# Loading each pair of samples with four DMAs over 128 partitions instead of eight over 32

**Profiler page.** The page is one execution under the profiler, slowest core; times in us unless marked ns, Lnnn a source line. Parts: engine busy times, 40 slices in busy tenths (PEclk is TensorE's granted clock), DMA queues, the critical chain, the costliest instruction groups (busy, mean ns, idle before and its releaser), DMA issues.

```text
span 833.2 us, 17872 instructions
## 1 busy us (share of the span) xinstructions
PE 808.3 (97%) x3572; PEld 668.5 (80%) x3573; DVE 449.6 (54%) x466; ACT 280.6 (34%) x515; POOL 27.4 (3%) x61
## 2 busy tenths in 40 slices
PE   3899999999999999999999999999999999999996
PEld 2688888888888888888888888888888888888885
DVE  5756676466665434676663466665443344344432
ACT  2423334342433223333432333333332332232232
POOL 3000000000000000000000000000000000000000
PEclk9899999999999999999999999999999999999999
DMA  4544443444433324444332434433332232233232
GB/s 140 167 125 134 144 140 85 121 123 147 123 104 101 88 72 126 130 142 126 110 101 81 121 122 142 134 102 91 97 100 67 76 101 79 72 101 90 74 88 76
DMA packets 74271, 90.87 MB, mean 109 GB/s; under 512 B 13844, under 2 KB 65044, under 8 KB 74260
## 3 DMA queue, kind: packets, MB, share of 16 engines
q1 hardware_dynamic: 64020, 57.19, 22.3%
q10 hardware_dynamic: 10240, 33.56, 15.3%
HBM read 57.15 MB, written 33.55 MB: 109 GB/s over the span
## 4 chain that ended last, share of the span: by engine, by line
PE 96%; DMA 1%; DVE 1%; issue 1%; SPq 1%; ACTq 0%; POOL 0%; POOLq 0%; ACT 0%; DVEq 0%
PE z_ps L431 14%; PE first_ps L431 14%; PE z_ps L430 14%; PE first_ps L430 14%; PE z_ps L433 14%; PE first_ps L433 13%; PE y_ps L445 4%; PE y_ps L446 4%; PE y_ps L444 4%; DMA w_nat<-in_L_cond_weight_dram 1%; SPq L343 0%; DMA slot_row<-table_i 0%; DMA ids_i<-in_itok_B_dram 0%; PE first_ps L411 0%; ACTq L192 0%
## 5 line engine op out<-in xcount | busy, mean ns | idle before, releaser
L430 PE MATMUL z_ps<-w_hi,xt_hi 128*128 (+1 forms) x528 | 205.5, 389 | 0.0
L431 PE MATMUL z_ps<-w_lo,xt_hi 128*128 (+1 forms) x528 | 205.4, 389 | 0.0
L430 PE MATMUL first_ps<-w_hi,xt_hi 128*128 x528 | 205.4, 389 | 0.0
L431 PE MATMUL first_ps<-w_lo,xt_hi 128*128 x528 | 205.4, 389 | 0.0
L433 PE MATMUL z_ps<-w_hi,xt_lo 128*128 (+1 forms) x512 | 199.2, 389 | 0.0
L433 PE MATMUL first_ps<-w_hi,xt_lo 128*128 x480 | 186.7, 389 | 0.0
L715 DVE STREAM_TRANSPOSE x_turned<-x_in 128x1024 f32<-128x1024 f32 x67 | 143.6, 2143 | 23.9 <-issue 19.5
L524 ACT ACTIVATE xt_hi<-x_turned 128x1024 fp32r<-128x1024 f32 x67 | 71.1, 1061 | 227.7 <-DVE x_turned L715 227.7
L724 DVE TENSOR_TENSOR xt_lo<-x_turned,xt_hi 128x1024 fp32r<-128x1024 f32 x62 | 76.1, 1228 | 77.8 <-ACT xt_hi L524 77.8
L430 PEld LDWEIGHTS z_ps<-w_hi,xt_hi 128*128 128x128 f32 x528 | 99.2, 188 | 20.9
L430 PEld LDWEIGHTS first_ps<-w_hi,xt_hi 128*128 128x128 f32 x528 | 99.1, 188 | 20.8
(11 more groups left out here) (119 smaller groups left out, 444.0 us busy)
## 6 DMA issues: line engine op xcount, KB each, us to landing
x_in<-in_x_dram SPq DMA_DIRECT2D x544, 64.0 KB, 2.0
out_dram<-y ACTq DMA_DIRECT2D x128, 256.0 KB, 3.1
w_nat<-in_L_cond_weight_dram SPq DMA_DIRECT2D x128, 128.0 KB
w_nat<-in_L_cond_weight_dram SPq DMA_DIRECT2D x4, 512.0 KB, 4.3
w_turned<-in_L_cond_weight_dram SPq DMA_DIRECT2D x2, 512.0 KB, 3.8
y<-in_L_cond_weight_dram SPq DMA_DIRECT2D x2, 512.0 KB, 5.1
x_turned<-in_L_cond_weights_dram SPq DMA_DIRECT2D x2, 256.0 KB, 3.9
ids_i<-in_itok_B_dram SPq DMA_DIRECT2D x2, 0.5 KB, 2.1
```

The costliest lines, as they stand in the source:

```text
L430: nc.tensor.matmul(to, xt_hi[h][:, t, :], whi, start=(t == 0), stop=False)
L431: mm = nc.tensor.matmul(to, xt_hi[h][:, t, :], wlo, start=False, stop=last and not pair)
```

**Timings so far.**

| | before |
|---|---|
| median of 3 runs | 834.94 us (834.28 to 834.99) |
| profiled execution | 834.99 us, span 833.2 us |
| TensorE busy | 808.3 us, 97% |
| VectorE busy | 449.6 us, 54% |
| ScalarE busy | 280.6 us, 34% |
| DMA moved | 90.87 MB, 109 GB/s on average |
| x loads | 544 DMAs of 64.0 KB, median 2.0 us from issue to landing |
| the first weight chunks | w_nat<-in_L_cond_weight_dram x4, 512.0 KB, 4.3 us to landing |

**Task.**

```python
def reference(x, itok_B_0_15, itok_B_3_7, L0_cond_weights, L1_cond_weight):
    # x [128, 64, 1024], L0 [16, 64, 64], L1 [8, 1024, 1024]
    x = x + einsum('bct,bcd->bdt', x, L0_cond_weights[itok_B_0_15])
    x = x + einsum('bsi,boi->bso', x, L1_cond_weight[itok_B_3_7])
    return x
```

**Modification.**

`load_x` splits a sample by its 32-channel halves (index b) instead of by its column quarters (index a). One DMA now writes 256 columns of all 128 partitions, where it wrote two runs of 256 columns into 32 partitions. There are four DMAs of 128 KB for a slot instead of eight of 64 KB; every element goes to the same place in runs of 1 KB as before, and the count that a semaphore reaches per slot is halved with the number of DMAs.

```diff
-    x_quarters = x.rearrange("n (b r) (a m) -> n a r b m", a=BLOCKS, r=BLOCK)
+    x_blocks = x.rearrange("n (b r) (a m) -> n b a r m", a=BLOCKS, r=BLOCK)
...
-        PER_X = 2 * BLOCKS * 16
+        PER_X = BLOCKS * 16
...
-                for half, sample in enumerate(samples):
-                    for a in range(BLOCKS):
-                        to = x_in[h][a * BLOCK:(a + 1) * BLOCK, half * HALF:(half + 1) * HALF]
-                        sp.dma_start(to.rearrange("r (b m) -> r b m", m=QUARTER),
-                                     x_quarters[bass.ds(sample, 1), a].rearrange("n r b m -> (n r) b m")
+                for first_block, sample in zip((0, BLOCKS // 2), samples):
+                    for b in range(BLOCKS // 2):
+                        at = (first_block + b) * QUARTER
+                        sp.dma_start(x_in[h][:, at:at + QUARTER],
+                                     x_blocks[bass.ds(sample, 1), b].rearrange("n a r m -> (n a) r m")
                                      ).then_inc(x_loaded[h], 16)
```

**Outcome.** Slower: a run takes 0.56% more time than it did.

| | before | after |
|---|---|---|
| median | 834.76 us (834.28 to 834.99, 4 runs) | 839.27 us (838.96 to 839.48, 4 runs) |
| ratio | | 1.0056, 95% interval 1.0044 to 1.0067 |
| span of the profiled execution | 833.2 us | 837.6 us |
| first main product of TensorE starts at | 32.53 us | 36.94 us |
| from there to the end of the span | 800.7 us | 800.7 us |

The kernel became 4.5 us slower. The last rows of the table already say where: the first main product comes 4.4 us later, the span is 4.4 us longer, and all that follows the first product takes the same time to a tenth of a microsecond. In these two kernels the loss lies before the loop.

The account below looks back on a forecast made before the run. The prediction took TensorE to bound the kernel, with only the start to gain: of 0.9 to 1.6 us earlier chunk issue about 1.0 us was kept, 834.9 - 1.0 = 833.9 us, range 832.7 to 835.0 us.

Parts of the forecast that it names:

- TensorE sets the loop's time, and the later loads are worth nothing: Main loop: TensorE never waits for x, so the 60-odd later loads only free SyncE's queue and gain nothing.
- four issues are shorter than eight: Start, SyncE's queue: issuing the first x takes 2.2 to 3.0 us instead of 3.85, last chunks issued 0.9 to 1.6 earlier.
- bytes and descriptors of x are unchanged: All x loads: 64 rows of 1 KB eight times become 128 rows four times; only the DMA instructions halve.
- The rival: Start: second x in fewer, larger pieces delays the last weight chunk by about 1 us or more; 835.9 us, slower chance 0.04.
- the expected gain: Start: of 0.9 to 1.6 us earlier issue of the last weight chunks, about 1.0 us is kept, as DMA engines are busy.

**Why the prediction was wrong.**

**The outcome and its cause.** The change made the kernel 4.5 us slower (839.27 against 834.76 us), because each of the new x loads runs on 4 of the 16 DMA engines, and the first x and the weight chunk issued behind it are wanted at once. The source of one load is 4 column quarters of 32 rows each, so its outermost dimension has size 4; in the kernel before it was the 32 rows. While the first x was awaited, at 22 to 23 us, the DMA share (mean busy share of the 16 engines) was 0.25 at 92 GB/s, where it had been 0.99 at 223 GB/s. Six further kernels were run; all of them also mask two table values per slot in registers, which costs 2.5 us by itself, so they are compared with each other. With the same four DMAs of 128 KB over the same 128 partitions, read instead as 128 rows from the source, the share was 1.03 and the main products began at 30.84 us instead of 36.30 us. With the first x in eight DMAs of the old size, each from a source of 2 quarters, the share was 0.13 to 0.14 and the kernel took 846.58 us, against 837.71 us with the loads of the kernel before. The Trainium skill, page "DMA: Bandwidth & Descriptors", section "Why a DMA increments its semaphore by 16 and not by 1", states that a DMA runs on the largest number of engines, up to 16, that divides the outermost dimension of both its sides. By that rule, the loads of the kernel before have 16, the new ones 4 and those of two quarters 2, and all three traces agree.

**Right, as far as the noise lets one see: TensorE sets the loop's time, and the later loads are worth nothing.** From the first main product to the end, the span had 800.7 us before and after. With the eight old loads put back for the first x alone the kernel took 837.88 us, against 837.71 us with the old loads throughout and the same register masking, which is within the intervals.

**Right, but small: four issues are shorter than eight.** They took 2.99 us instead of 3.85, at the long end of the forecast 2.2 to 3.0 us. The 3.0 us were those of the weight loads of the loop, and part of them was put down to register work. It wasn't that: the same four DMAs from a source of 128 rows were issued in 1.88 us.

**The step that failed: bytes and descriptors of x are unchanged, so its transfer is as long as before.** The prediction compared bytes and rows of 1 KB, gave the transfer no term in its sum, and expected both the x and the last chunks earlier. It was the walk through the source that decided on how many engines the bytes travel. The 512 runs of 1 KB of the first x were started from 21.1 to 24.0 us before and from 21.2 to 29.6 us after, and the transpose of x began at 30.52 us instead of 24.84.

The next weight chunk, which all engines share, was held up twice. Its issue took 1.67 us instead of 0.35. And of the 16 counts by which it is reported as landed, twelve came at 26.6 to 27.0 us and the other four at 29.8 to 31.5 us, where all sixteen had come at 25.7 to 26.2 us; so GpSimd could use it at 31.52 us instead of 26.27. The Trainium skill, page "DMA: Bandwidth & Descriptors", section "Queues, rings and completion order", states that each engine takes its descriptors in the order of its ring. The trace agrees: the quarter of the chunk on the four engines came behind x, and from 30 to 31 us, with x's runs all done, chunk rows alone were moved at a share of 0.25.

**The trace of before had the warning in it.** The loop's weight loads have a source of the same build, 4 blocks outermost, and the prediction even used their issue time as its model for the new form. Their windows in the kernel before, from the end of their issue (42.33 us) to the issue of the next x (43.58 us), are these (columns: length; busy time of TensorE, its weight loads, VectorE, ScalarE and GpSimd; clock, DMA share, GB/s):

```profile
42.00:43.00 1.00, 1.00 (x6) 0.84 (x5) 0.00 (x0) 0.00 (x0) 0.00 (x0) 1.00 0.27 84
43.00:44.00 1.00, 1.00 (x6) 0.83 (x5) 0.00 (x0) 0.23 (x1) 0.00 (x0) 1.00 0.27 95
```

A DMA share of 0.27 at 84 to 95 GB/s, with four issues one behind the other, is that of four engines. There it costs nothing that the trace shows, since TensorE never waits for one of these chunks; at the start x is wanted at once.

**The rival was of the wrong kind.** The slower outcome was foreseen at 835.9 us, with the second x crowding the last weight chunk, and the chance of 0.04 for slower rested on that alone. It also called the window next to 26 to 28 us nearly idle at a share of 0.17, but that is the share of 30 to 32 us; from 28 to 30 us it was 1.06. In the changed kernel the second x was not started before 31.9 us, when the first x and the first of the three chunks had landed. Some crowding there was, of another kind. The first x ran at 95 runs of 1 KB per us while the other twelve engines were idle (23 to 24 us), and at 42 when they carried weight chunks (28 to 29 us). From 24 us on, 333 of its runs were left; they took 5.6 us, where the first rate would give 3.5 us (an estimate from this trace). So about 2 us of its lateness came from the chunks beside it, and the rest from the four engines themselves.

**Was the expected gain there at all?** The forecast was that the earlier issue brings the start forward by about 1 us. On 16 engines it did: with four DMAs from a source of 128 rows the main products began at 30.84 us, against 31.89 us for the loads of the kernel before with the same masking. Little of it reached the end: the profiled spans were 835.0 and 835.4 us, as TensorE's wait on VectorE at 145 us grew by 0.6 us (1.34 against 0.72 us), and the times, 838.09 and 837.71 us, can't be told apart (ratios to before 1.0026 to 1.0054 and 1.0016 to 1.0041). Whether it would pay without the masking was not tried, and that form puts the values of x in other places, so it is no replacement.

**What to carry to other kernels.**

Before a DMA is merged or reshaped, look at the outermost dimension of its source as well as of its target: here 128 partitions and a source of 4 x 32 rows gave 4 engines, and a source of 128 rows gave 16. Read the DMA share in a window where only that load is in flight; in these runs a share near 0.25 or 0.13, with work waiting, was a load on 4 or 2 engines. A load on few engines also holds up what is issued behind it on the same queue. What this costs depends on how soon the data are wanted: the later loads in the loop cost nothing that shows in this kernel, and the first one 4.4 us.

**What the runs showed of the hardware.**

The time of an issue also depends on the form. A 128 KB load on 16 engines took a median of 333 ns on SyncE's queue, one on 4 engines 559 ns, with a longest of 3992 ns. Views of the x loads of the two kernels (duration in ns, least, median and most):

```profile
L345 SPq DMA_DIRECT2D x_in<-in_x_dram x272: 332/333/570, 18.7 to 807.8; - x136
```

```profile
L343 SPq DMA_DIRECT2D x_in<-in_x_dram x272: 548/559/3992, 18.5 to 811.3; - x136
```

The eight loads of 64 KB on two engines took 7.22 us to issue, against 3.85 us on 16 engines. So a queue whose loads sit on few engines was also slower in taking the next one; what exactly it waits for, no run here isolates.

One engine moved about 24 GB/s in runs of 1 KB, whether four were at work (95 to 97 GB/s from 34 to 37 us of the changed kernel) or two (47 to 49 GB/s), as long as the others were idle. With rows of 4 KB four engines moved 102 GB/s (30 to 31 us).

Register work isn't free either: two masked values per slot on each engine cost 2.5 us in 835, of which 1.5 us show as waits of TensorE on VectorE, although VectorE is busy for only 54% of the span.
